# Four score stacks of 72 and 75 rows, one fp32 down product per expert, and row maxima finished per half block

## What was changed

- Four stacks of q and of k instead of three. `first_scores` contracts 72 rows (before: 96, with 24 rows of zeros), `second_scores` 75 rows (before: 99). The memsets of zeros go; the ones of k are written by four DMAs from a small tile.
- q and k of a local block are computed at step -54 (before: -42), and their stacks read at -42 (before: -31). In a cross block k is at -60 and its stack at -46 (before: -48 and -32), q stays at -34 and its stack at -32.
- `first_scores` runs 14 steps ahead instead of 22, in the order of half blocks (four head pairs of both query tiles, then the other four), and the negated maxima are finished, turned and stored for 8 heads at a time, at -6/-4 and at 2/4.
- The down product is one fp32 product per unit with unsplit weights, loaded once; `h_hi` and `h_lo` and the split of the down weights go. It follows its unit by 4 steps instead of 6, from a ring of 6 `h_full` instead of 4.
- 15 expert units stand before the end of attention (from step 113), instead of 23 (from step 105).

```diff
-KS_ROWS, KT_ROWS = 96, 99
-AHEAD = 22
+KS_ROWS, KT_ROWS = 72, 75
+AHEAD = 14
+HH = H // 2
+NS = 4
-DOWN_LAG = 6
-H_RING = 5
-HI_LAG = 2
-LO_LAG = 2
-LOW_BY_POOL = 9
-FULL_RING = 4
+DOWN_LAG = 4
+FULL_RING = 6
-EARLY0, EARLY_STEP, EARLY = 105, 1, 23
+EARLY0, EARLY_STEP, EARLY = 113, 1, 15
...
-LOCAL_AT = {"q": -42, "q_hi": -39, "q_mid": -36, "stack": -31, "v": -28, "neg_max": -6, "nm_turn": -4, "o_even": 14,
+LOCAL_AT = {"q": -54, "q_hi": -51, "q_mid": -47, "k_stack": -42, "q_stack": -42, "v": -28, "neg_max0": -6, "nm_turn0": -4, "neg_max1": 2, "nm_turn1": 4, "o_even": 14,
-CROSS_AT = {"k": -48, "k_hi": -45, "k_mid": -42, "q": -34, "q_hi": -33, "q_mid": -32, "stack": -32, "v": -29,
-            "neg_max": -7, "nm_turn": -6, "o_even": 13, "o_odd": 18, "norm0": 20, "norm1": 22, "o_turn": 24,
+CROSS_AT = {"k": -60, "k_hi": -57, "k_mid": -54, "k_stack": -46, "q": -34, "q_hi": -33, "q_mid": -32, "q_stack": -32, "v": -29,
+            "neg_max0": -6, "nm_turn0": -4, "neg_max1": 2, "nm_turn1": 4, "o_even": 13, "o_odd": 18, "norm0": 20, "norm1": 22, "o_turn": 24,
...
             def read_stack(side, j):
-                if j >= 3:
-                    sp.wait_ge(t_scored, H * (j - 2))
-                else:
-                    sp.wait_ge(rows_zero[j], 1)
+                if j >= NS:
+                    sp.wait_ge(t_scored, H * (j - NS + 1))
...
-                    if name == "stack":
+                    if name == "k_stack":
                         read_stack(1, j)
+                    if name == "q_stack":
                         read_stack(0, j)
+                    if name == "q_stack" and j == 0:
+                        sp.wait_ge(ones_made, 1)
+                        for i in range(NS):
+                            sp.dma_start(k_stack[i][KS_ROWS:KT_ROWS],
+                                         ones_t[:, :].unsqueeze(1).to_broadcast([NPART, H, S])
+                                         ).then_inc(ones_stacked, 16)
...
+        def score_of(i):
+            return i % 8 // 4, 4 * (i // 8) + i % 4
...
-                qt, pair = i // 8, i % 8
+                qt, pair = score_of(i)
...
             def down(m):
-                pe.wait_ge(h_hi_ready, m + 1)
+                if e < E:
+                    pe.wait_ge(h_ready, routed(m) + 1)
+                else:
+                    pe.wait_ge(gu_read, m + 1)
...
-                for i, (w, h) in enumerate(((w_down_hi, h_hi), (w_down_lo, h_hi), (w_down_hi, h_lo))):
-                    if h is h_lo:
-                        pe.wait_ge(h_lo_ready, m + 1)
-                    last = pe.matmul(down_out(c), w[:, e, :], h[:, m % H_RING, :],
-                                     start=(m % NE == 0 and i == 0), stop=(m % NE == NE - 1 and i == 2),
-                                     skip_group_check=True)
-                last.then_inc(down_done, 1)
+                pe.matmul(down_out(c), w_down[:, e, :], h_full[:, m % FULL_RING, :],
+                          start=(m % NE == 0), stop=(m % NE == NE - 1),
+                          skip_group_check=True).then_inc(down_done, 1)
...
-                if name == "neg_max":
-                    dve.wait_ge(max_ready, H * (j + 1))
+                if name in ("neg_max0", "neg_max1"):
+                    half = int(name[-1])
+                    heads = slice(half * HH, (half + 1) * HH)
+                    dve.wait_ge(max_ready, H * j + HH * (half + 1))
...
-            def low_part(m):
-                dve.wait_ge(h_hi_ready, m + 1)
...
-            def high_part(m):
...
-                two = slice(2 * k, 2 * k + 2)
-                pool.tensor_scalar(w_down_hi[:, two, :], w_down[:, k % 2], 1.0, 0.0, ALU.mult,
-                                   ALU.add).then_inc(down_split, 1)
...
-                pool.tensor_tensor(w_down_lo[:, two, :], w_down[:, k % 2], w_down_hi[:, two, :].bitcast(F32),
-                                   ALU.subtract).then_inc(down_split, 1)
```

More of the change, by code:

```diff
@@ L111, in tasks_at @@
     return out
-STEPS = range(-48, LAST)
-A_TASKS = [t for n in STEPS for t in tasks_at(n) if t[0] in ("q", "k", "v", "nm_turn")]
+STEPS = range(-60, LAST)
+A_TASKS = [t for n in STEPS for t in tasks_at(n) if t[0] in ("q", "k", "v", "nm_turn0", "nm_turn1")]
 K_ORDER = [j for n in STEPS for name, j in tasks_at(n) if name == ("q" if is_local(j) else "k")]
@@ L193, in decoder_layer @@
         parts = [sb("q_parts", [P, NPART, S], BF16), sb("k_parts", [P, NPART, S], BF16)]
-        q_stack = [sb(f"q_stack{i}", [P, H, S], BF16) for i in range(3)]
-        k_stack = [sb(f"k_stack{i}", [P, H, S], BF16) for i in range(3)]
+        q_stack = [sb(f"q_stack{i}", [P, H, S], BF16) for i in range(NS)]
+        k_stack = [sb(f"k_stack{i}", [P, H, S], BF16) for i in range(NS)]
         v_ones = [sb(f"v_ones{i}", [P, NT, H, VW]) for i in range(3)]
         row_max = [sb(f"row_max{i}", [P, NT, H]) for i in range(2)]
-        nm_rest = sb("nm_rest", [P, 2, NT, H])
-        nm = sb("nm", [P, NT, NPART, H], BF16)
-        nm_t = sb("nm_t", [NPART * H, S], BF16)
+        nm_rest = sb("nm_rest", [P, 2, NT, HH])
+        nm = sb("nm", [P, 2, NT, NPART, HH], BF16)
+        nm_t = sb("nm_t", [NPART * HH, S], BF16)
+        ones_t = sb("ones_t", [NPART, S], BF16)
         probs = sb("probs", [P, PT_RING, NT * S])
@@ L231, in decoder_layer @@
         w_bc = [stack[:, h:h + 2, :].rearrange("p h s -> p (h s)").bitcast(F32)
-                for stack, first in ((q_stack[2], 8), (k_stack[2], 4)) for h in range(first, H, 2)]
+                for stack, first in ((q_stack[0], 8), (k_stack[0], 4)) for h in range(first, H, 2)]
         downT = w_bc.pop()
-        spare = q_stack[2][:, 0:8, :].rearrange("p h s -> p (h s)").bitcast(F32).rearrange("p (a b c) -> p a b c",
+        spare = q_stack[0][:, 0:8, :].rearrange("p h s -> p (h s)").bitcast(F32).rearrange("p (a b c) -> p a b c",
                                                                                           a=2, b=2)
@@ L237, in decoder_layer @@
         h_full = sb("h_full", [P, FULL_RING, CH])
-        h_hi, h_lo = sb("h_hi", [P, H_RING, CH], F32R), sb("h_lo", [P, H_RING, CH], F32R)
-        spare = k_stack[2][:, 0:4, :].rearrange("p h s -> p (h s)").bitcast(F32).rearrange("p (a n d) -> p a n d",
+        spare = k_stack[0][:, 0:4, :].rearrange("p h s -> p (h s)").bitcast(F32).rearrange("p (a n d) -> p a n d",
                                                                                           a=2, d=D)
@@ L252, in decoder_layer @@
         masks_ready = sem("masks_ready")
-        ld_gu, ld_route = [sem("ld_gu0"), sem("ld_gu1")], sem("ld_route")
-        rows_zero = [sem(f"rows_zero{i}") for i in range(3)]
-        ones_fixed, cols_fixed = sem("ones_fixed"), sem("cols_fixed")
+        ld_gu, ld_route, ld_down = [sem("ld_gu0"), sem("ld_gu1")], sem("ld_route"), sem("ld_down")
+        ones_made, ones_stacked, cols_fixed = sem("ones_made"), sem("ones_stacked"), sem("cols_fixed")
         res_ready = sem("res_ready")
@@ L264, in decoder_layer @@
         scr_written = [sem("q_scr"), sem("k_scr")]
-        stacked = [[sem(f"{x}_stacked{i}") for i in range(3)] for x in "qk"]
+        stacked = [[sem(f"{x}_stacked{i}") for i in range(NS)] for x in "qk"]
         v_ready = sem("v_ready")
@@ L367, in read_stack @@
             def read_stack(side, j):
-                if j >= 3:
-                    sp.wait_ge(t_scored, H * (j - 2))
-                else:
-                    sp.wait_ge(rows_zero[j], 1)
+                if j >= NS:
+                    sp.wait_ge(t_scored, H * (j - NS + 1))
                 rows = NPART * HD
-                dst = (q_stack, k_stack)[side][j % 3][0:NPART * rows].rearrange("p h t -> p (h t)")
+                dst = (q_stack, k_stack)[side][j % NS][0:NPART * rows].rearrange("p h t -> p (h t)")
                 src = scratch_rows(j, side)
@@ L381, in read_stack @@
                     for a in range(NPART):
-                        sp.dma_start(dst[rows * a:rows * (a + 1)], src).then_inc(stacked[1][j % 3], 16)
+                        sp.dma_start(dst[rows * a:rows * (a + 1)], src).then_inc(stacked[1][j % NS], 16)
             for n in STEPS:
@@ L391, in _ @@
                         write_parts(1, j)
-                    if name == "stack":
+                    if name == "k_stack":
                         read_stack(1, j)
+                    if name == "q_stack":
                         read_stack(0, j)
-                    if name == "stack" and j == 1:
+                    if name == "q_stack" and j == 0:
[4 more added lines that the diff above has]
+                                         ).then_inc(ones_stacked, 16)
+                    if name == "q_stack" and j == 1:
                         sp.dma_start(w_cross[:], t["w_cross"]).then_inc(ld_cross, 16)
@@ L573, in task @@
                     last.then_inc(a_filled, 1)
-                elif name == "nm_turn":
+                elif name in ("nm_turn0", "nm_turn1"):
                     turn_a(name, j)
```

(62 more changed lines are left out.)

73 lines of the change are left out of this document (24 added, 49 removed).

## What the kernel has to compute

```python
x = _layernorm(x + attn(x))          # banded: |i - j| <= 64, softmax(q k^T / sqrt(8)) v, then w_out
x = _layernorm(x + xattn(x, ctx))    # rotary q and k, full 256 x 256 softmax per head
x = _layernorm(x + ffn(x))

def _L0_ffn_ref(x, ...):
    top_vals, top_idx = jax.lax.top_k(x @ router_w.T, 2)
    gates = jax.nn.sigmoid(top_vals)
    w_full = zeros((N, 16)).at[arange(N)[:, None], top_idx].add(gates)
    gate, up = split(einsum('nc,ech->neh', x, gate_up_w))
    out_all = einsum('neh,ehc->nec', silu(gate) * up, down_w)    # every expert, 16 of them
    moe = einsum('ne,nec->nc', w_full, out_all)
    shared = (silu(x @ shared_gate_w.T) * (x @ shared_up_w.T)) @ shared_down_w.T
    return moe + shared
```

## The kernel as it stood

| | |
|---|---|
| median of 3 runs | 289.51 us (288.67 to 289.58) |
| profiled execution, own time | 291.79 us |
| profiled execution, span | 290.0 us |
| mean granted TensorE clock | 0.926 |
| TensorE busy | 242.5 us, 84% |
| VectorE busy | 213.8 us, 74% |
| ScalarE busy | 158.9 us, 55% |
| GpSimd busy | 152.9 us, 53% |

### Its profile

One profiled execution on the slowest core, in us unless ns is written; L12 is line 12 of the kernel. 1 busy time (PEld: TensorE's weight loads), 2 busy tenths in 40 slices (PEclk: granted clock), 3 DMA queues, 4 the chain that ended last, 5 costly groups with the idle time before them and its releaser, 6 DMA issues.

```text
span 290.0 us, 6252 instructions
## 1 busy us (share of the span) xinstructions
PE 242.5 (84%) x2040; PEld 182.6 (63%) x2040; DVE 213.8 (74%) x536; ACT 158.9 (55%) x379; POOL 152.9 (53%) x251
## 2 busy tenths in 40 slices
PE   3529888896997895994893979999999989999991
PEld 2313556574575574673462545778887989989991
DVE  6826854564665896784874698788888997999893
ACT  2360236374465483473472456687778559557670
POOL 8380141563364372471982880278444474778790
PEclk9995968799799998997799689999999999999998
DMA  6376626036016036048138311322331353325810
GB/s 183 82 190 151 192 61 163 2 99 153 3 53 167 6 98 176 3 113 215 61 118 190 103 57 53 119 73 59 83 81 39 78 102 86 91 76 118 153 41 18
DMA packets 24232, 28.34 MB, mean 98 GB/s; under 512 B 2760, under 2 KB 21512, under 8 KB 23048
## 3 DMA queue, kind: packets, MB, share of 16 engines
q1 hardware_dynamic: 23664, 27.69, 37.8%
q10 hardware_dynamic: 536, 0.26, 0.3%
HBM read 24.01 MB, written 3.74 MB: 96 GB/s over the span
## 4 chain that ended last, share of the span: by engine, by line
PE 41%; DMA 19%; DVE 13%; issue 13%; POOL 7%; SPq 2%; ACT 2%; POOLq 0%; ACTq 0%; DVEq 0%
DMA q_stack<-scratch_parts 14%; PE ps_s L638 8%; PE ps_o L501 8%; PE ps_t L481 5%; PE ps_s L458 5%; DMA w_down<-w_down_dram 3%; POOL h_full L1172 3%; PE ps_t L638 2%; PE ps_o L656 2%; DVE h_lo L870 2%; PE ps_a L563 2%; PE ps_a L656 2%; DMA scratch_parts<-k_parts 2%; DVE q_stack L855 1%; PE ps_s L452 1%
## 5 line engine op out<-in xcount | busy, mean ns | idle before, releaser
L736 DVE TENSOR_REDUCE row_max<-ps_s 128x2 f32<-128x384 f32 (+1 forms) x128 | 76.2, 620 | 45.6 <-PE ps_s L458 43.7
L915 ACT ACTIVATE probs<-ps_t 128x384 f32<-128x384 f32 (+1 forms) x128 | 68.1, 543 | 58.1 <-PE ps_t L481 57.0
L458 PE MATMUL ps_s<-k_stack,q_stack 96*128 96x192 bf16 (+1 forms) x256 | 51.3, 286 | 15.4 <-DMA q_stack<-scratch_parts 13.1
L481 PE MATMUL ps_t<-q_stack,k_stack 99*128 99x192 bf16 (+1 forms) x256 | 49.6, 277 | 1.3 <-DMA q_stack<-nm_t 1.1
L458 PEld LDWEIGHTS ps_s<-k_stack,q_stack 96*128 96x128 bf16 x256 | 24.4, 106 | 34.1 <-DMA q_stack<-scratch_parts 14.1
L1172 POOL TENSOR_TENSOR h_full<-q_stack,k_stack 128x256 f32<-128x256 f32 x35 | 29.7, 863 | 14.3 <-DVE q_stack L860 8.8
L501 PE MATMUL ps_o<-probs,v_ones 128*32 128x192 f32 (+1 forms) x512 | 35.2, 399 | 0.0
L1006 ACT ACTIVATE h_hi<-h_full 128x256 fp32r<-128x256 f32 x72 | 29.8, 414 | 8.5 <-POOL h_full L1172 8.4
L452 PE MATMUL ps_s<-band,ident_b 128*128 128x384 bf16 x64 | 24.5, 382 | 10.9 <-DMA q_stack<-scratch_parts 9.9
L870 DVE TENSOR_TENSOR h_lo<-h_full,h_hi 128x256 fp32r<-128x256 f32 x63 | 33.0, 524 | 0.6 <-ACT h_hi L1006 0.4
L1172 POOL TENSOR_TENSOR h_full<-q_stack 128x256 f32<-128x256 f32 x29 | 24.3, 848 | 15.0 <-DVE q_stack L855 8.3
(11 more groups left out here) (159 smaller groups left out, 554.9 us busy)
## 6 DMA issues: line engine op xcount, KB each, us to landing
k_stack<-scratch_parts SPq DMA_DIRECT2D x24, 192.0 KB
q_stack<-scratch_parts SPq DMA_DIRECT2D x8, 576.0 KB
k_stack<-scratch_w SPq DMA_DIRECT2D x35, 128.0 KB, 3.0
q_stack<-scratch_w SPq DMA_DIRECT2D x29, 128.0 KB, 2.9
w_gu<-w_gu_dram SPq DMA_DIRECT2D x9, 256.0 KB, 3.2
scratch_parts<-k_parts SPq DMA_DIRECT2D x24, 64.0 KB
scratch_parts<-q_parts SPq DMA_DIRECT2D x8, 192.0 KB, 2.2
w_down<-w_down_dram SPq DMA_DIRECT2D x9, 128.0 KB, 3.8
```

Source lines behind the costliest of these rows:

```text
L458: last = pe.matmul(dst[:, k * width:(k + 1) * width], q_stack[j % 3][0:KS_ROWS, h, qt * P:(qt + 1) * P], k_stack[j % 3][0:KS_ROWS, h, k0:k ...
L481: last = pe.matmul(dst[:, kt * width:(kt + 1) * width], k_stack[j % 3][0:KT_ROWS, h, kt * P:(kt + 1) * P], q_stack[j % 3][0:KT_ROWS, h, q0 ...
L736: dve.tensor_reduce(row_max[j % 2][:, qt, 2 * pair:2 * pair + 2], ps_s[unit % 2][:, 0:2 * width].rearrange("p (k w) -> p k w", k=2), AX.X, ...
L915: act.activation(probs[:, unit % PT_RING, 0:width], ps_t[unit % 2][:, 0:width], ACT.Exp, scale=SCALE).then_inc(exp_done, 1)
```

## Expected

Up to about 206 us the kernel was taken as a lockstep of TensorE and VectorE, broken by late q and k stacks. Sum: 289.5 - 20 - 5 + 7 - 6 + 3 = 268.5 us; predicted 269 us, range 260 to 281.

## Measured

Change in run time: +3.1%.

The kernel after takes 298.65 us (median of 4, 297.62 to 303.09) against 289.54 us before: ratio 1.0313, 95% interval 1.0269 to 1.0357. It is 9.1 us slower; 269 us was predicted, range 260 to 281. Some executions of every kernel run in a slower state; all ratios here leave them out, while medians are over all executions, so the ratios are the firmer numbers.

The account below looks back on a forecast made before the run.

Parts of the forecast that it names:

- Seventeen microseconds of stack waits lie on the path, so that 20 us come off: First 181 us: earlier stack reads remove seventeen us of TensorE waits, less VectorE's limit, plus some clock; 20 us off.
- 3 us for new chains and collisions: Allowance in the sum for new chains and for collisions: 3 us added.
- Filling 14 score units instead of 22 takes off another 5 us: Before the first exponential: eight fewer score units to fill, at about 0.7 us each; another 5 us off.
- The fp32 product adds 7 us, and 6 come back where h_lo held the units up: Experts: one fp32 down product adds 0.1 x 72 = 7 us to TensorE; h_lo leaving the 222 to 256 us chain returns some 6.
- Eight units move behind attention: about even, since they leave full steps: Expert units moved behind attention: claimed about even, with no term of their own in the sum.
- The way to slower that the prediction named: VectorE and the shorter first-score lead keep steps as long, waits change name, fp32 adds 7 us: 293 us; slower 0.05.

## Review

### Why the prediction was wrong

**The main cause of the slowdown**, 298.65 us instead of 289.5, is in two parts, each worth some 4 us where it was taken away: second-half row maxima that are sent beside large stack reads, and eight expert units that moved behind attention without shortening the steps that they left. Both come with the lead of the first scores, 14 steps instead of 22, which allows the second half of the maxima only inside the block and the first expert unit, which waits for all row maxima, only at step 113. The time itself is lost from step 96 on, 129.0 us to the end instead of 120.3; the stages ahead, which were to win 20 us and more, won 1.7.

1. The maxima of the second half block, a 12 KB transfer at step 4 needed at step 8, go out 0.1 to 0.7 us behind a 576 KB stack read, take 5.9 to 6.5 us instead of 2 to 3, and stop TensorE for 9.1 us in four blocks. With the stack reads made to wait for them they took 2.15 us, the waits inside the blocks fell to 0.4 us, and the kernel took 294.5 us (ratio to the kernel before 1.0141) instead of 298.65 (1.0313).
2. Eight expert units moved behind attention, where the stage grew from 69.3 to 79.2 us, while the steps that they left, 96 to 127, lost only 1.2 us. With the first scores 22 steps ahead again and all maxima before the block, 15 early units took 294.5 us (1.0169) and 23 took 290.8 us (1.0014). The time from step 96 to the end shows it too: 126.0 to 130.7 us in all six profiles with 15 early units and the fp32 product, 120.0 and 122.1 in the two with 23 and the fp32 product.

The longer lead alone mends neither part: with 22 steps of lead, but the second-half maxima still sent inside the block and 15 early units, the kernel took 301.6 us.

**Seventeen microseconds of stack waits lie on the path, so that 20 us come off.** This step failed, and it is the largest miss. The waits did vanish, 23.0 us to none, as foreseen. But part of the gain was taken by a wait that the prediction had only in its 3 us for new chains and collisions: the q stacks of the cross blocks are read at step 0 of a block and the early reads of k at step 2, and at step 4 the new second-half maxima go out. That cost 9.1 us of waits. The 576 KB read ahead of the maxima is not itself one of the early ones: it stands at step -32 in both kernels, and its longer lead, 18 steps instead of 10, comes only from the first scores that start later. Steps 0 to 95 took 129.7 us instead of 130.5. With the collision taken out they took 125.2 us, 5.3 less than before and not 17: TensorE still stood idle for 15.0 us of them (21.2 before), 7.0 of it for two layer norms, 2.4 for the small VectorE operations of the maxima and 2.9 for copies of ScalarE. I had counted only the lead between read and use, not what else needs the transfer engines at that moment, nor what stands next in line when a wait goes. The Trainium skill (DMA: Bandwidth & Descriptors, Issuing engines are not separate DMA queues) says that transfers from different engines end on the same 16 DMA engines and interleave; the trace agrees that an issue from ScalarE is no protection: 6.30 us beside the stack reads, 2.15 us without.

**Filling 14 score units instead of 22 takes off another 5 us.** Wrong; step 0 starts at 38.3 us instead of 39.2. The chain to step 0 goes through the maxima of the first half, not through the number of score units. The last reduction they need ends at 28.7 us, the four small VectorE operations and the turn last until 33.3, and the transfer, beside the loads of the next blocks, takes 5.0 us. Before, the remaining first scores ran under that chain; now it lies bare. The four small operations take 3.8 us, where in the kernel before they took 0.8, and most of it is one of them:

```profile
30.17 2.24 DVE L778 TENSOR_TENSOR nm<-nm_rest,nm 128x16 bf16<-128x16 f32 x1
...
30.04 2.34 POOL L1136 TENSOR_TENSOR x_tok<-x_tok,out_bias 128x1024 f32<-128x1024 f32 x1
```

The median of this VectorE operation is 0.18 us. Here it ended within 0.03 us of a GpSimd addition that in the kernel before was done at 20.7 us, ahead of all maxima. So some 3 us of the foreseen 5 went here; that the one held the other up is what the two rows suggest, and no run took it away. With 22 units of lead and q and k prepared early, step 0 even came at 44.6 us, 5.4 later than before, which ate nearly all of the 6.0 us gained in steps 0 to 95.

**The fp32 product adds 7 us, and 6 come back where h_lo held the units up.** This held in its sum. A late unit starts every 1.14 us instead of 1.04, and TensorE is busy 6.8 us more in sum. With the product alone changed in the kernel before, the time was 289.3 us, ratio 0.9969 (0.9913 to 1.0025), and the stage behind attention 69.0 us against 69.3.

**Eight units move behind attention: about even, since they leave full steps.** This failed, by some 4 us. Behind attention TensorE is full, and eight units cost it 8 x 1.14 = 9.1 us, near the 9.9 by which the stage grew. The steps they left should have lost as much. In the kernel before, with this alone changed, they did: 42.9 us instead of 51.0, behind attention 77.7 instead of 69.3. In the kernel after they took 49.8 us, for reasons that its trace shows in part. With a lead of 14 steps, eight first scores stand in steps 106 to 113, where before there were none. The last of them falls in the step of the first expert unit, which by the program waits until all row maxima have been read. The timeline of the kernel after:

```profile
188.73 0.38 PE L481 MATMUL ps_t<-q_stack,k_stack 75*128 75x256 bf16 x2
...
189.41 1.29 DVE L732 TENSOR_REDUCE row_max<-ps_s 128x2 f32<-128x512 f32 x2
...
190.80 0.36 PE L639 MATMUL ps_s<-y2T_hi,w_gu_hi 128*128 128x256 f32 x1 [1.69 <-issue]
```

TensorE stands still for 1.69 us until the last two reductions end at 190.70. Soon after, its clock falls, in the windows of the same kernel:

```profile
188.00:192.00 4.00, 2.31 (x22) 1.73 (x26) 3.64 (x17) 1.62 (x5) 0.00 (x0) 1.00 0.01 4
192.00:197.00 5.00, 5.00 (x37) 3.60 (x36) 2.44 (x10) 2.59 (x7) 0.00 (x0) 0.66 0.00 0
```

So the steps without the units are not steps at full speed. This is not all of it: with 22 steps of lead and no such pause the steps 96 to 127 still took 46.7 us at a clock of 0.89, where the kernel before with the same 15 units took 42.9 at 1.00. Why the clock is lower there was not settled, and the kernel before with both 15 units and the fp32 product, which would tell whether the product has a part in it, was not run.

**The way to slower that the prediction named**, waits that change their name while the fp32 product adds 7 us (293 us), had the right first half: idle time of TensorE was 47.5 us before and is 47.7 after. It laid the extra time to the product, which alone is neutral, and gave the whole case 5%, too little weight.

### What to carry to other kernels

Before crediting a wait that an earlier transfer will remove, list what else is issued at the new moment, above all small transfers with a short deadline; let the large one wait on the small one's semaphore, since its place in a list of steps doesn't time it on an engine that only issues. Such a wait holds back everything behind it in that engine's list, here a weight load, and an engine that waits for that load can become the next thing in line. Reducing how far a stage runs ahead shortens the fill only if the chain to the first use is shorter too, and it moves that work into the body, here into steps that had been free for other work. Count work moved behind the last stage at full price, and credit the steps that it leaves only by what those steps take without it at the clock that they then get.

### What the runs showed of the hardware

- A 12 KB transfer issued from ScalarE, on its own queue, 0.68 us after a 576 KB read from SyncE took 6.30 us; with the read held back it took 2.15 us. Its own packets ran in 0.27 us either way; they began 4.96 us after the issue beside the read and 1.36 us after it without. The Trainium skill (DMA: Bandwidth & Descriptors, Queues, rings and completion order) describes each DMA engine as serving its queues in turn, packet by packet; by that rule the small transfer would have run among the packets of the read. The trace does not show that: it began when 66 to 74 packets of 8 KB were through, and the read has 72.
- Short pauses of TensorE can be followed by a lower granted clock, and need not be. After stops of 3.04 and 3.18 us it was 0.50 and 0.52 (132 to 137 and 158 to 161.5 us); after 1.69 us without a matmul it was 1.00 until 192 us and then 0.66 over 5 us, with TensorE busy throughout; after 1.75 and 1.16 us it stayed at 1.00 (110.6 to 116 and 90 to 95 us). The Trainium skill (TensorE: Matmul & The Clock Gate, What's actually happening) has the clock follow how busy the engine has recently been, between two levels only; the mix of 0.66 fits a part at 1.2 GHz and a part at 2.4.
- A VectorE operation on 128x16 elements took 2.24 us beside a GpSimd addition of 2.34 us, and 1.13 beside a GpSimd subtraction of 1.28; both times the two ended within 0.04 us of each other. Its median is 0.18 us.
- The stage behind attention is steady to 0.1 us: 79.2 to 79.3 us in all six profiles with 15 early units and the fp32 product. The spread between executions is made in the attention part: for one and the same kernel steps 0 to 95 took 119.0 us at a clock of 0.96 and 123.4 at 0.92.
